# A graph layer kernel: TensorE's program cut into announced branch targets, its warm-up moved into the second instruction block, and weight loads issued without an in-flight limit

**Profile.** The page is one execution under the profiler, slowest core; times in us unless marked ns, Lnnn a source line. Parts: engine busy times, 40 slices in busy tenths (PEclk is TensorE's granted clock), DMA queues, the critical chain, the costliest instruction groups (busy, mean ns, idle before and its releaser), DMA issues.

```text
span 127.3 us, 4495 instructions
## 1 busy us (share of the span) xinstructions
PE 119.7 (94%) x2025; PEld 110.2 (87%) x2025; DVE 71.6 (56%) x146; ACT 47.1 (37%) x90; POOL 24.6 (19%) x55
## 2 busy tenths in 40 slices
PE   3999999999997999979999999999999999999990
PEld 3977999999997998968899999988798888788970
DVE  2678999803200303524923019789837799967741
ACT  4176800000000003400890639389942598007110
POOL 5028799800580000000072000000000000000000
PEclk9999999999999999999999999999999999999998
DMA  4999999999999999999779996899990000000004
GB/s 128 382 406 417 410 422 394 407 415 390 430 407 422 409 430 409 425 409 379 296 224 404 389 402 270 306 407 420 420 394 21 0 0 0 5 0 0 0 5 124
DMA packets 5853, 36.83 MB, mean 289 GB/s; under 512 B 1181, under 2 KB 1278, under 8 KB 1482
## 3 DMA queue, kind: packets, MB, share of 16 engines
q1 hardware_dynamic: 5138, 36.38, 71.1%
q10 hardware_dynamic: 696, 0.17, 0.7%
HBM read 36.15 MB, written 0.39 MB: 287 GB/s over the span
## 4 chain that ended last, share of the span: by engine, by line
PE 88%; DVE 4%; DMA 3%; issue 2%; ACT 1%; DVEq 0%
PE ps L684 85%; DMA xa<-x 3%; DVE stats L488 2%; PE ps L834 1%; DVE u L654 1%; PE ps L865 1%; DVE mv L492 1%; DVE xa L678 0%; PE ps L818 0%; DVE u L520 0%; DVE a_s L658 0%; DVE a_s L519 0%; ACT set_a_hi L359 0%; ACT w96t L426 0%; DVE rstd L496 0%
## 5 line engine op out<-in xcount | busy, mean ns | idle before, releaser
L684 PE MATMUL ps<-h_t,raw 128*64 128x96 f32 x768 | 33.0, 247 | 1.0 <-issue 1.0
L684 PEld LDWEIGHTS ps<-h_t,raw 128*64 128x64 f32 x768 | 32.0, 137 | 2.0 <-issue 1.8
L464 DVE TENSOR_TENSOR w_lo<-raw,w_hi 128x2048 fp32r<-128x2048 f32 (+1 forms) x11 | 22.4, 2090 | 0.0
L684 PE MATMUL ps<-k_t,raw 128*64 128x96 f32 x512 | 22.3, 247 | 0.0
L684 PEld LDWEIGHTS ps<-k_t,raw 128*64 128x64 f32 x512 | 21.6, 137 | 0.4 <-issue 0.2
L352 ACT ACTIVATE w_hi<-raw 128x2048 fp32r<-128x2048 f32 x10 | 18.7, 1907 | 6.5 <-DMA raw<-weights 6.5
L390 ACT ACTIVATE dsq<-deg 96x2 f32<-96x2 f32 x1 | 0.2, 204 | 34.2 <-DVE deg L580 34.2
L684 PE MATMUL ps<-q_t,raw 128*64 128x96 f32 x256 | 11.1, 247 | 0.7 <-issue 0.7
L684 PEld LDWEIGHTS ps<-q_t,raw 128*64 128x64 f32 x256 | 10.8, 137 | 0.9 <-issue 0.8
L684 PE MATMUL ps<-ident 128*128 128x128 f32 x38 | 7.1, 359 | 2.1 <-POOL digit L270 2.1
L400 ACT ACTIVATE arena<-arena,nmx 96x96 f32<-96x96 f32 x16 | 5.7, 361 | 8.5 <-DVE nmx L604 8.5
(11 more groups left out here) (148 smaller groups left out, 159.1 us busy)
## 6 DMA issues: line engine op xcount, KB each, us to landing
raw<-weights SPq DMA_DIRECT2D x34, 1024.0 KB, 7.4
xa<-x SPq DMA_DIRECT2D x1, 384.0 KB, 3.5
out<-xa SPq DMA_DIRECT2D x1, 288.0 KB, 2.6
out<-xa ACTq DMA_DIRECT2D x1, 96.0 KB, 2.1
xa<-bias_rows SPq DMA_DIRECT2D x2, 16.0 KB
bt<-bias_t ACTq DMA_DIRECT2D x1, 24.0 KB, 12.2
ecol_i<-edge_cols ACTq DMA_DIRECT2D x1, 18.0 KB, 3.5
arena<-edge_rows ACTq DMA_DIRECT2D x1, 12.0 KB
```

Source lines behind the costliest of these rows:

```text
L464: dve.tensor_tensor(w_lo[:, i % SPLIT_RING, s], raw[:, raw_slot(c), s], w_hi[:, i % SPLIT_RING, s].bitcast(f32), ALU.subtract)\
L684: return pe.matmul(o, l, r, start=start, stop=stop, skip_group_check=shared)
```

**Timings so far.**

- median of 3 runs: 129.26 us (129.22 to 129.58)
- profiled execution: 129.09 us, span 127.3 us
- TensorE matmul busy: 119.7 us (94%), 2025 instructions
- TensorE weight load busy: 110.2 us (87%), 2025 instructions
- VectorE / ScalarE / GpSimd busy: 71.6 / 47.1 / 24.6 us
- chain that ended last: PE 88%, DVE 4%, DMA 3%, issue 2%, ACT 1%
- weights and inputs read: 36.15 MB, 287 GB/s over the span
- instruction queue q8: 16 packets, 0.26 MB

**Task.**

```python
h = relu(layernorm(x))
q, k, v = h @ wq.T + bq, h @ wk.T + bk, h @ wv.T + bv
q2, k2, v2 = heads(q @ wiq.T + biq), heads(k @ wik.T + bik), heads(v @ wiv.T + biv)   # 16 heads of 64
attn = softmax(q2 @ k2.T / 8 + mask(edge_index, edge_type))
x = x + (attn @ v2) @ wo.T + bo
h = relu(layernorm(x)); x = x + h @ W_edges.T + bias      # W_edges: 1536 edge weights scattered into 1024x1024
h = relu(layernorm(x)); x = x + A2 @ (h @ W.T + b)         # A2: normalized adjacency with loops
h = relu(layernorm(x)); x = x + A3 @ (relu(A3 @ (h @ W1) + b1) @ W2) + b2
```

**Change tried.** TensorE's program is cut into labelled parts. `announce` marks the place at which a coming branch is announced; `cut` ends a part with a branch that is never taken (a register of zero compared with zero) and names part n + 2 as its target if taken and part n if not; `part` ends one with a plain branch. The branch of cut n is announced right behind cut n - 1. The dummy matmuls move behind the first half of chunk 1 of q in the program: TensorE begins with a jump there, runs them, jumps back to its beginning and later jumps over them. SyncE's wait for chunk n - 3 is dropped, so chunks wait for a raw place alone.

```diff
--- before.py
+++ after.py
@@ -50,12 +50,12 @@
 LOADS = WHOLE + PARTED
 RAW_RING = 6
 SPLIT_RING = 5
-IN_FLIGHT = 3
 
 
 WARM_UP = 10
 KEEP_BUSY = (5, 4)
 ROWS = N + 1
+CUTS = 12
 
 
 def gnn_kernel(nc, x, weights, bias_t, bias_rows, b1_row, edge_cols, edge_w, edge_rows, type_w, out):
@@ -243,8 +243,6 @@
                         sp_.wait_ge(whole_used, WHOLE.index(old) + 1)
                     else:
                         sp_.wait_ge(lo_done, TPC * (split_index(old) + 1))
-                if IN_FLIGHT <= n < len(WHOLE):
-                    wait_raw(sp_, LOADS[n - IN_FLIGHT])
                 sp_.dma_start(raw[:, raw_slot(c), :], weights[stored(c)]).then_inc(raw_in[raw_slot(c)], 16)
                 if c == ("iq", 1):
                     sp_.wait_ge(ev("x_parts"), 1)
@@ -683,6 +681,30 @@
             def mm(o, l, r, start, stop, shared=False):
                 return pe.matmul(o, l, r, start=start, stop=stop, skip_group_check=shared)
 
+            never = pe.alloc_register("never")
+            pe.reg_mov(never, 0)
+            ahead = []
+
+            def announce():
+
+                ahead.append(pe.mark_branch_hint_location())
+
+            def at(name):
+
+                nc.switch_bb(f"pe_{name}", parent=nc.cur_bb.parent)
+
+            def cut(n):
+
+                pe.br_lt(never, 0, on_true=f"pe_part{n + 2}", on_false=f"pe_part{n}").branch_hint(ahead[n])
+                at(f"part{n}")
+                if n + 1 < CUTS:
+                    announce()
+
+            def part(n):
+
+                pe.br(f"pe_part{n}")
+                at(f"part{n}")
+
             def wait_split(c, tile):
 
                 pe.wait_ge(lo_done, TPC * split_index(c) + tile + 1)
@@ -695,7 +717,7 @@
                 zh, zl = parts_of[z]
                 return [(zh, hi), (zh, lo), (zl, hi)]
 
-            def weights_stay(name, ci, z):
+            def weights_stay(name, ci, z, between=None):
 
                 c = (name, ci)
                 wait_raw(pe, c)
@@ -713,10 +735,14 @@
 
                 if ci < CPL - 1:
                     for t in range(TPC):
+                        if t and between:
+                            between()
                         for ot in range(KT):
                             last = columns_of(ot, t)
                 else:
                     for ot in range(KT):
+                        if ot == KT // 2 and between:
+                            between()
                         for t in range(TPC):
                             last = columns_of(ot, t)
                         if ot == KT // 2 - 1:
@@ -763,9 +789,9 @@
                     last = mm(ps[r, bank, k * N:(k + 1) * N], rows[:, c0:c0 + DH], a_s[:], True, True)
                 return last
 
-            pe.wait_ge(consts, 5)
-            keep_busy(WARM_UP)
-
+            pe.br("pe_warm")
+            at("first")
+            announce()
             pe.wait_ge(ev("scale0"), 1)
             for b in range(2):
                 pe.wait_ge(ev("h0"), b + 1)
@@ -783,12 +809,26 @@
             for b in range(3):
                 last = mm(ps[:, 5 + b, :], coef[:], erow[:, b * HALF:(b + 1) * HALF], True, True)
             last.then_inc(ev("cells"), 1)
-            weights_stay("q", 1, h_t)
+
+            def warm_up():
+
+                pe.br("pe_second")
+                at("warm")
+                pe.wait_ge(consts, 5)
+                keep_busy(WARM_UP)
+                pe.br("pe_first")
+                at("second")
+
+            weights_stay("q", 1, h_t, warm_up)
             pe.wait_ge(ev("h_t"), 2)
-            for ci in range(2, CPL):
+            cut(0)
+            for ci in (2, 3):
                 weights_stay("q", ci, h_t)
-            for ci in range(CPL):
+            for ci in (0, 2):
+                cut(1 + ci // 2)
                 weights_stay("k", ci, h_t)
+                weights_stay("k", ci + 1, h_t)
+            cut(3)
 
             pe.wait_ge(ev("counted"), EC)
             pe.wait_ge(ev("edge_rows"), 4)
@@ -799,16 +839,17 @@
 
             pe.wait_ge(ev("q_t"), 2)
             weights_stay("iq", 0, q_t)
-            for ci in range(1, CPL):
-                weights_stay("iq", ci, q_t)
+            weights_stay("iq", 1, q_t, lambda: cut(4))
+            weights_stay("iq", 2, q_t)
+            weights_stay("iq", 3, q_t, lambda: cut(5))
 
             pe.wait_ge(ev("k_t"), 2)
-            for ci in range(2):
-                weights_stay("ik", ci, k_t)
+            weights_stay("ik", 0, k_t)
+            weights_stay("ik", 1, k_t, lambda: cut(6))
             pe.wait_ge(ev("present"), 1)
             pe.transpose(ps[0:N, 5, 2 * N:3 * N], cnt[:, 0, :], ident[0:N, 0:N]).then_inc(ev("cnt_tr"), 1)
-            for ci in range(2, CPL):
-                weights_stay("ik", ci, k_t)
+            weights_stay("ik", 2, k_t)
+            weights_stay("ik", 3, k_t, lambda: cut(7))
 
             pe.wait_ge(ev("iq_t"), 2)
             weights_stay("v", 0, h_t)
@@ -824,8 +865,11 @@
                         last = mm(ps[0:N, 4 + 2 * pair + odd, k * N:(k + 1) * N], q2t[r, kt, :], k2t[r, kt, :], True, True)
                         if k == 3:
                             last.then_inc(ev("scores"), 1)
-            for ci in range(1, CPL):
+            cut(8)
+            for ci in (1, 2):
                 weights_stay("v", ci, h_t)
+            cut(9)
+            weights_stay("v", 3, h_t)
 
             def transpose_probs(banks):
                 for b in banks:
@@ -847,15 +891,16 @@
 
             pe.wait_ge(ev("v_t"), 1)
             pe.wait_ge(ev("adjacency"), 2)
-            for ci in range(2):
-                weights_stay("iv", ci, k_t)
+            weights_stay("iv", 0, k_t)
+            cut(10)
+            weights_stay("iv", 1, k_t)
             transpose_probs(range(3))
             pe.wait_ge(ev("thirds"), 1)
             mm(ps[0:DH + 1, 7, 4 * N:5 * N], thirds[:], a2t[:], True, True)
             transpose_probs((3,))
             pe.wait_ge(ev("v_t"), 2)
-            for ci in range(2, CPL):
-                weights_stay("iv", ci, k_t)
+            weights_stay("iv", 2, k_t, lambda: cut(11))
+            weights_stay("iv", 3, k_t)
 
             def transpose_v2(blocks):
                 pe.wait_ge(ev("probs_t"), 4)
@@ -890,6 +935,7 @@
             pe.wait_ge(ev("a2_sum"), 1)
             transpose_v2(range(4))
             attention(range(4))
+            part(12)
             residual_layer("o", "attn", ev("attn_l"), ev("o_part"))
 
             def edge_weights(chunks):
@@ -900,6 +946,7 @@
                                   c == 0 and i == 0, c == EC - 1 and i == 2)
                 return last
 
+            part(13)
             pe.wait_ge(ev("b_lo"), 1)
             pe.wait_ge(ev("stats1"), 1)
             into_parts(pick_b[:, 0, :], b_parts, (0,)).then_inc(ev("l1b_mm"), 1)
```

**Estimate beforehand.** The prediction took TensorE to bound the kernel where the change acts. It summed 129.26 - 1.68 (gaps) + 0.80 (branches and announcements) = 128.38 us, said as 128.4, 8 times in 10 between 127.0 and 130.2 us.

**After the run.** Change in run time: +8.3%.

The changed kernel took 140.50 us (median, 139.65 to 142.41), the kernel before 129.42 us in the same comparison. The ratio is 1.083 with a 95% interval of 1.077 to 1.090: slower, where faster was forecast. The profiled execution took 139.65 us with a span of 137.9 us, 10.6 us more than before.

The account below looks back on a forecast made before the run.

Parts of the forecast that it names:

- the three gaps: In TensorE's chain of waits at 38.4, 55.7 and 62.6 us: 0.70, 0.81 and 0.17 us, taken for late 16 KB instruction blocks.
- The moved warm-up costs nothing if both blocks stay loaded: At the start of TensorE's program: moving the dummy matmuls, with their jumps, was claimed to cost nothing.
- the sum: For the whole kernel: 129.26 - 1.68 + 0.80 = 128.38 us, said as 128.4.
- the 1.68 us: In TensorE's chain of waits: the gain from closing the three gaps, subtracted from 129.26 us.
- 0.8 us: In TensorE's program: the cost added for about sixteen branches and as many announcements, 0.80 us in the sum.
- Dropping the in-flight limit: In SyncE's chunk loads: no wait for the third chunk before, claimed worth nothing, with a risk of delayed code.
- strongest way to the other side: In code loading or TensorE's sequencer: deeper queue delays blocks, or jumps drain it (2.4 us in all); 130.0 us; slower 0.31.
- 0.15 us for a jump: In TensorE's sequencer: every jump might drain it for 0.15 us, 2.4 us in all.

**Why the prediction was wrong.**

The forecast was 128.4 us, faster by the gaps that announced branches would close. The kernel took 140.5 us instead of 129.4 us.

**The main cause, shown.** The prediction took the three gaps for code that arrives late and said that an announced branch would start its fetch earlier. It took the announcement for a load in addition to the ordinary one; it takes the place of the ordinary one. Code comes in packets of 16 KB, 16 in the kernel before, and the stands there begin after 1464, 2230 and 2486 records, about a multiple of 256 apart. In the straight program a packet is served 2.5 to 3.7 us after TensorE enters a block (the first five); it is taken for the next block. The first announced branch points two parts on, past the next block (block 2) into block 3, and the early load of block 2 is lost to it. TensorE reached block 2 and stood 5.15 us, until 1.5 us after the end of a code packet that was served only then. With the announced branches alone, without the moved warm-up, the hole was 5.26 us and the kernel took 134.06 us beside 129.03 us. With the moved warm-up and its jumps alone there was no such hole. Without the first announcement the hole moved from block 2 to block 3 (6.14 us, 134.54 us). Without the second, a further one of 2.97 us appeared where the announcements begin again. With the targets in the part that follows at once, the early packet vanished altogether, before any of the branches had run; that kernel took 170.41 us, partly perhaps because each of its branches takes 176 to 198 ns. Once each part is announced two ahead, the chain keeps itself supplied: no further gap in 743 records with the announced branches alone.

Entering a block was free at some places and not at others: the kernel before stood 0.70, 0.81 and 0.17 us at three of them, while with the jumps alone no code packet was served from 3.92 to 22.96 us, in which TensorE ran through the first block and the second and into the third without a stand.

**The second cause, shown.** "The moved warm-up costs nothing if both blocks stay loaded" was the other wrong step. All three kernels with the jumps have x landing 5.0 to 5.75 us after its issue; the kernel before and the five variants without jumps have 3.4 to 3.7 us. The jumps alone took 133.69 us beside 129.03 us. Only in the kernels with jumps is a code packet served while x is loaded, and the single packets show what it does. The completion of x is reported in sixteen parts, each by a packet of 4 bytes behind that part's data. In the changed kernel fifteen parts are in by 4.20 us; the 4-byte packet of the last starts at 5.16 us, as the code packet (4.05 to 5.16 us) ends, and is reported at 6.19 us. With SyncE's limit put back the last one starts at 4.76 us, behind a code packet that ends at 4.75 us. With the jumps alone six data packets of x follow one another from 3.91 to 5.53 us behind a code packet that ends at 3.92 us. So one sixteenth of x waited behind the code packet. The records don't name the DMA engine of a packet; that it was the same is inferred from these times. That the code packet comes so early fits the jump into the second block, if entering a block starts a load, as the packets 2.5 to 3.7 us behind the entries of the kernel before suggest; no run tests that by itself.

**The clock, a term missing from the sum.** After the two long idle stretches (2.1 us for x, 5.15 us for code) TensorE ran at a granted clock of 0.55 and 0.50: 54 records instead of 79 in 3.8 us after the late x, 67 instead of 132 in 5.2 us after the hole. With the announced branches alone, block 2 took 8.0 us instead of 5.28 us, so the clock added 2.7 us to the 5.3 us of the hole.

**The sum as it measured.** The late x with its slow stretch cost 3.4 us, the stretch that ends with the hole 5.4 us, and the slow clock and the second hole of 1.41 us together 4.5 us; closed gaps gave back 2.7 us. That makes 10.6 us, the difference of the spans. The second hole comes only with jumps and announcements together, which also need 18 code packets where each alone needs 16. Two blocks loaded twice would fit that; no run shows which blocks they were, and the cause of the second hole stays open.

**Where the reasoning held.** The small gaps were late code: each ends 1.4 to 1.5 us after a code packet, as the long stands do. Their worth was under-read: 2.7 us came back, not the 1.68 us that the prediction called the most. Matmul records overlap (each lasts about 0.25 us, and two begin every 0.08 us), so a row of idle time comes out short: from start to start, the three gaps take 0.86, 0.97 and 0.33 us more than the undisturbed pace, 2.2 us together. The rest is pauses too short for a row of their own. The cost of the branches was over-estimated: 0.8 us was put in for about sixteen of each. The trace has 15 branches and 12 announcements; a never-taken branch takes 68 ns and an announcement 31 ns in TensorE's sequencer, and blocks with them run in 5.28 us, like undisturbed ones before. Dropping the in-flight limit, SyncE's wait for the third chunk before, was put down as worth nothing with a risk of delayed code; it is 0.6% slower alone (129.59 us beside 129.03 us, 1.002 to 1.010), and in the changed kernel it makes no difference that can be measured (1.083 without the limit, 1.074 with it). The "strongest way to the other side" named the deeper queue and jumps that drain the sequencer, at 130.0 us; neither was the mechanism. Its 0.15 us for a jump was the author's guess, from no row of the kernel before: in the changed kernel the branches that don't jump took 68 to 98 ns, and the three that do 323, 181 and 201 ns, in TensorE's sequencer. The only taken branches are the three jumps of the warm-up, and they cost through the code packet in front of x.

**What to carry to other kernels.**

A hint for code loading can take the place of the load it is meant to help; here that was a hole of 5.26 us. Before many are placed, place one, list the code packets, and see that the block that comes next is still loaded before TensorE arrives; the entry into a chain of hints needs as much thought as the chain. Here the targets lay two blocks on or in the block already entered; an announcement whose target is exactly the next block was not measured. A code packet that falls on a load at the start can delay all of it: here x landed 5.0 to 5.75 us after its issue in place of 3.4 to 3.7 us. Price a stand of TensorE with the slow clock behind it: here 5.3 us of standing cost 8 us.

**What was not expected of the hardware.**

- A stand for code ends 1.4 to 1.5 us after the 16 KB packet (1.0 to 1.2 us long) has ended, in the kernels before and after; over all variants it is 1.2 to 1.7 us. A fresh block of the kernel before needs 5 to 6.2 us from the entry into the block before it while the DMA engines are full (share 0.99 to 1.02), about as long as TensorE takes for 256 instructions there (5.28 us).
- A never-taken branch in an unbroken chain of announcements costs TensorE nothing visible: blocks with one run in 5.28 us, as without. These are the sequencer's rows in the kernel after (line, operation, count: shortest/median/longest ns, first to last start in us):

```profile
L690 PEldq BRANCH_PREFETCH_HINT  x12: 31/31/46, 3.0 to 81.3; - x12
```

```profile
L698 PEldq COMPARE_BRANCH  x12: 68/68/98, 17.5 to 86.9; - x12
```

- With two jumps at the start of TensorE's program, into the second block and back, a load of 384 KB (x) landed 1.5 to 2.2 us later (5.0 to 5.75 us after its issue, before 3.51 us), behind one code packet.
- With the jumps alone no code packet was served for 19 us (3.92 to 22.96 us) while TensorE ran in three blocks, the first among them. So at least three were held at once, unless code came by a way that the packets don't show.
